# Edges placed for the weight matrix by TensorE products of one-hots in place of indirect stores

## The diff under test

`prepare` no longer stores edges for the weight matrix to HBM. VectorE counts the places as before, in other instructions (16-bit data, one scan over all classes, sums by halves). Then, for each of the 160 columns of 125 edges, it makes the one-hot of the place's low 7 bits and two scaled one-hots of its chunk number, and TensorE multiplies them into one PSUM accumulator of 128 x 440, which ends up holding for every place a code of source and target, and the weight. In every second column ScalarE does the scaling. Classes start at multiples of two chunks, so there are 220 chunks where there were 188, and `build_weights` looks its class up once for two chunks. The first norm moves from VectorE to ScalarE; the 14 pieces of feed-forward weights are quantised and turned in `mix_and_route` and no longer in `prepare`. The second sorting, for the attention, runs on VectorE between the columns.

```diff
-NCHUNK = (E + CLASSES * (P - 1)) // P
+PAIR = 2
+NPAIR = (E + CLASSES * (PAIR * P - 1)) // (PAIR * P)
+NCHUNK = NPAIR * PAIR
...
 def build_weights(nc, c, mix):
@@ PE
+                u = n // PAIR
-                if n % PACK == 0:
-                    pack = pe.value_load(c.chunk_pack[0:1, n // PACK:n // PACK + 1], min_val=0, max_val=CLASSES ** PACK - 1)
-                owner = (pack >> (5 * (n % PACK))) & (CLASSES - 1)
+                if n % (PAIR * PACK) == 0:
+                    pack = pe.value_load(c.pair_pack[0:1, u // PACK:u // PACK + 1], min_val=0, max_val=CLASSES ** PACK - 1)
+                if n % PAIR == 0:
+                    owner = (pack >> (5 * (u % PACK))) & (CLASSES - 1)
+                    first = bass.ds((owner & 7) * QW, QW)
+                    pe.wait_ge(zeroed, (owner >> 2) + 1)
+                    pe.sem_inc(tiles_awaited, 1)
                 pe.wait_ge(one_hots, n + 1)
-                pe.wait_ge(zeroed, (owner >> 2) + 1)
-                pe.sem_inc(tiles_awaited, 1)
-                pe.matmul(product[:, bass.ds((owner & 7) * QW, QW)], member[:, n % RING, :], source[:, n % RING, :],
+                pe.matmul(product[:, first], member[:, n % RING, :], source[:, n % RING, :],
                           start=False, stop=False, skip_group_check=True).then_inc(chunks, 1)
...
 def prepare(...)
@@ DVE
+            link(v.tensor_tensor(member, spread(class16[:], 1, CLASSES), number, ALU.is_equal))
+            link(v.tensor_tensor_scan(so_far[:].rearrange("p b j -> p (b j)"), continued.rearrange("p b j -> p (b j)"),
+                                      member.rearrange("p b j -> p (b j)"), 0.0, ALU.mult, ALU.add))
...
+            def columns(first, end):
+                for j in range(first, end):
+                    after(dve, moved, j - RING + 1)
+                    v.tensor_scalar(low_hot[:, j % RING, :], c.iota[0:EP, 0:P], low[:, j:j + 1], None, ALU.is_equal)
+                    if j % 2 == 1:
+                        v.tensor_scalar(high_hot[:, j % RING, 0, :], c.iota[0:EP, 0:NCHUNK], high[:, j:j + 1], None, ALU.is_equal
+                                        ).then_inc(plain_hots, 1)
+                    else:
+                        v.tensor_scalar(high_hot[:, j % RING, 0, :], c.iota[0:EP, 0:NCHUNK], high[:, j:j + 1], code[:, j:j + 1],
+                                        ALU.is_equal, ALU.mult)
+                        v.tensor_scalar(high_hot[:, j % RING, 1, :], c.iota[0:EP, 0:NCHUNK], high[:, j:j + 1], raw.weight[:, j:j + 1],
+                                        ALU.is_equal, ALU.mult).then_inc(hots, 1)
@@ PE
+            for j in range(EJ):
+                if j == TOTALS_AT:
+                    count_totals(nc, pe, c, k, EP, NT)
+                if j % 2 == 1:
+                    pe.wait_ge(scaled, j // 2 + 1)
+                else:
+                    pe.wait_ge(hots, j // 2 + 1)
+                pe.matmul(chunk_ps[:, 0:2 * NCHUNK], low_hot[:, j % RING, :], high_hot[:, j % RING, :, :].rearrange("p v n -> p (v n)"),
+                          start=(j == 0), stop=(j == EJ - 1)).then_inc(moved, 1)
+                if j >= LOCAL_FROM and (j - LOCAL_FROM) % LOCAL_EVERY == 0 and done < NT:
+                    turn(done)
+                    done += 1
@@ ACT
+            def scale_column(j):
+                act.wait_ge(plain_hots, j // 2 + 1)
+                nc.scalar.mul(high_hot[:, j % RING, 1, :], high_hot[:, j % RING, 0, :], raw.weight[:, j:j + 1])
+                nc.scalar.mul(high_hot[:, j % RING, 0, :], high_hot[:, j % RING, 0, :], code[:, j:j + 1]).then_inc(scaled, 1)
+            def normalise(t):
+                act.wait_ge(raw.x_loaded[t], 16)
+                nc.scalar.activation(scratch[:], c.x[:, t, :], ACT.Copy, accum_out=total[:, t:t + 1]).then_inc(summed, 1)
...
+                nc.scalar.activation(centred[:, t % 2, :], c.x[:, t, :], ACT.Identity, bias=away[:, t:t + 1]).then_inc(centres, 1)
+                act.wait_ge(centres, t + 1)
+                nc.scalar.activation(scratch[:], centred[:, t % 2, :], ACT.Square, accum_out=squares[:, t:t + 1]).then_inc(squared, 1)
...
+            for j in range(EJ):
+                if j % 2 == 1:
+                    scale_column(j)
+                if j >= LOCAL_FROM and (j - LOCAL_FROM) % LOCAL_EVERY == 0 and done <= NT:
+                    if done < NT:
+                        normalise(done)
+                    take_turned(done - 1)
+                    if done < NT:
+                        finish(done)
+                    done += 1
@@ POOL
-            for j in range(EJ):
-                pool.indirect_dma_start(out=chunk_rows, out_offset=bass.IndirectOffsetOnAxis(ap=chunk_address[:, j:j + 1], axis=0),
-                                        in_=chunk_row[:, j, :], in_offset=None).then_inc(sorted_rows, 16)
...
 def mix_and_route(...)
+    at_step = [range(s * (WIDE + THIN) // (NT + 2), (s + 1) * (WIDE + THIN) // (NT + 2)) for s in range(NT + 2)]
+    turned_ps = ps("weight_turned_ps", [P, KT // 2, P])
@@ SP, behind load_expert(sp, 0, ...)
+            for n, (w, b, rows) in enumerate(wide_tiles):
+                after(sp, turned, 2 * (n - 1))
+                sp.dma_start(raw_wide[0:rows, n % 2, :], (q_gate, q_up)[w][b * P:b * P + rows, :]).then_inc(wide_here[n % 2], 16)
...
@@ PE, at the end of each step
+                if 1 <= t:
+                    for n in at_step[t - 1]:
+                        turn_weight(n)
@@ DVE
-            pipeline(dve, NT, [(2, add_mixed), (2, lambda t, j, r: norm.vector(dve, t, j, moments=False)), (0, choose)])
+            for s in range(NT + 2):
+                for n in at_step[s]:
+                    quantise(n)
+                if s < NT:
+                    add_mixed(s, s % 2, s // 2)
+                    norm.vector(dve, s, s % 2, moments=False)
+                if s >= 2:
+                    choose(s - 2, s % 2, (s - 2) // 2)
```

More of the change, by code:

```diff
@@ L406, in scalar, with prepare @@
             self.nc.scalar.copy(target, self.turned_ps[:, half, :, :]).then_inc(self.taken, 1)
[L409 to L418, removed]
+def prepare(nc, c, raw, edge_rows, token_rows, mixing, spare):
+    RING = 8
+    LOCAL_FROM, LOCAL_EVERY, EARLY = 4, 8, 2
+    ROWS_AT, SCANS_AT, TOTALS_AT, PLACES_AT, OWNERS_AT = 24, 44, 50, 64, 84
@@ L455, in prepare @@
+        patterns = sem("class_patterns_ready")
+        step = sem("sorting_step")
+        other_step = sem("attention_order_step")
+        counted = sem("classes_counted")
+        class_totals = sem("class_totals_ready")
+        owners_counted = sem("pair_owners_counted")
+        owners_ready = sem("pair_owners_ready")
+        hots = sem("place_one_hots")
+        plain_hots = sem("plain_one_hots")
+        scaled = sem("one_hots_scaled")
+        moved = sem("edge_columns_moved")
         zeros_ready = sem("zeros_ready")
@@ L458, in prepare @@
         tokens_filled = sem("tokens_filled")
[L459 to L472, removed]
+        power_ready = sem("minus_half_ready")
+        summed = sem("mixing_summed")
+        averaged = sem("mixing_averaged")
+        centres = sem("mixing_centred_ready")
+        squared = sem("mixing_squared")
+        varied = sem("mixing_variance_ready")
+        inverted = sem("mixing_inverse_ready")
+        normal = sem("mixing_normal_ready")
+        turned = sem("mixing_turned")
+        taken = sem("mixing_taken")
         block = ctx.enter_context(nc.Block())
@@ L476, in _ @@
         def _(sp):
-            sp.wait_ge(empty_ready, 1)
+            sp.wait_ge(empty_ready, 2)
             sp.dma_start(edge_rows.rearrange("(p s) k -> p (s k)", p=P),
                          empty_edges[:].rearrange("p s k -> p (s k)")).then_inc(edges_filled, 16)
-            for n, (w, b, rows) in enumerate(wide_tiles):
-                after(sp, wide.done, n - 1)
-                sp.dma_start(raw_wide[0:rows, n % 2, :], (q_gate, q_up)[w][b * P:b * P + rows, :]).then_inc(wide_here[n % 2], 16)
@@ L483, in _ @@
[L483 to L492, removed]
@@ L497, in _ @@
         @block.tensor
         def _(pe):
-            count_totals(nc, pe, c, kc, EP, CLASSES)
-            pe.wait_ge(owners_counted, 1)
[L501 to L514, removed]
-                else:
-                    pe.wait_ge(thin.done, n - WIDE + 1)
-                    for b in range(FB):
-                        cols = min(P, FF - b * P)
-                        ins = pe.transpose(turned_ps[0:cols, n % 2, 0, b, :], level_thin[:, n % 2, b * P:b * P + cols], c.ident[:])
-                ins.then_inc(turned, 1)
-                if 1 <= n <= NT:
-                    norm.tensor(pe, n - 1, (n - 1) % 2)
@@ new lines, in turn @@
+            def turn(t):
+                pe.wait_ge(normal, t + 1)
+                for half in range(2):
+                    after(pe, taken, 2 * t + half - 1)
+                    for b in range(KT // 2):
+                        first = (half * (KT // 2) + b) * P
```

(135 more changed lines are left out.)

320 lines of the change are left out of this document (189 added, 131 removed).

## The computation

```python
# first half of the first layer: x is [1250, 1024], W is built from the edge list
W = jnp.zeros((1024, 1024)).at[row, col].add(nnz_weight)   # row = src or dst end of the edge
x = x + _layernorm(x) @ W.T + bias
# then: 8-expert layer (top 1), graph attention over all edges, feed-forward with
# blockwise 4-bit quantised weights (block 16) and activations
...
def fp4_quant_dequant(x):
    xb = x.reshape(x.shape[:-1] + (x.shape[-1] // 16, 16))
    scale = jnp.maximum(jnp.max(jnp.abs(xb), -1, keepdims=True) / 6.0, 1e-12)
    idx = jnp.searchsorted(_MID, jnp.abs(xb / scale))
    return (_GRID[idx] * jnp.sign(xb / scale) * scale).reshape(x.shape)
```

## Baseline

| | before |
|---|---|
| median of 3 runs | 1954.28 us (1953.42 to 1955.34) |
| the profiled execution's own time | 1956.16 us |
| its span in the profile | 1954.4 us |
| PE busy (matmul) | 1454.1 us (74%) |
| DVE busy | 1110.3 us (57%) |
| ACT busy | 445.9 us (23%) |
| POOL busy | 865.0 us (44%) |
| mean granted TensorE clock | 0.951 of full speed |

### Profiler output for the unedited kernel

The page is one execution under the profiler, slowest core; times in us unless marked ns, Lnnn a source line. Parts: engine busy times, 40 slices in busy tenths (PEclk is TensorE's granted clock), DMA queues, the critical chain, the costliest instruction groups (busy, mean ns, idle before and its releaser), DMA issues. The chain is left out here.

```text
span 1954.4 us, 24178 instructions
## 1 busy us (share of the span) xinstructions
PE 1454.1 (74%) x6464; PEld 830.9 (43%) x6465; DVE 1110.3 (57%) x2595; ACT 445.9 (23%) x1359; POOL 865.0 (44%) x981
## 2 busy tenths in 40 slices
PE   0021110888999849999999486799999999869998
PEld 0011110333355524444444265566666666535554
DVE  8955350777333301112111286788989889659895
ACT  0010100110000000000000121467666666601010
POOL 0678776000211026666661142777777777200000
PEclk9999999999999869999999798899999999789999
DMA  8021111000200076656640321221122224020001
GB/s 331 16 65 28 25 28 14 1 1 1 109 1 1 0 296 209 236 197 218 232 157 22 97 78 45 59 61 57 54 56 56 58 55 54 12 110 11 22 33 41
DMA packets 66428, 153.66 MB, mean 79 GB/s; under 512 B 20793, under 2 KB 32048, under 8 KB 66230
## 3 DMA queue, kind: packets, MB, share of 16 engines
q0 software_dynamic: 28160, 58.99, 12.2%
q1 hardware_dynamic: 21414, 62.74, 8.9%
q10 hardware_dynamic: 16784, 31.07, 4.5%
HBM read 117.24 MB, written 35.16 MB: 78 GB/s over the span
## 5 line engine op out<-in xcount | busy, mean ns | idle before, releaser
L642 POOL DMA_INDIRECT chunk_rows<-chunk_row,chunk_address x160 | 211.3, 1320 | 104.1 <-issue 104.1
L903 PE MATMUL hidden_ps<-ixing_and_expert_weights,token_turned 128*128 x544 | 238.2, 596 | 0.2
L1226 POOL DMA_INDIRECT left_of_edge<-left_rows,gather_index x200 | 192.9, 965 | 86.7 <-issue 47.2
L862 POOL DMA_INDIRECT edge_rows<-edge_row,source_i x160 | 189.4, 1184 | 48.8 <-issue 48.8
L1329 ACT ACTIVATE edge_value<-left_of_edge,edge_value 128x64 f32<-128x64 f32 x800 | 195.8, 336 | 0.1
L274 PE MATMUL mix_product<-chunk_source,chunk_member 128*128 128x256 f32 x376 | 130.4, 434 | 79.0 <-DVE chunk_source L260 70.2
L977 DVE TENSOR_TENSOR expert_hidden<-hidden_ps,expert_bias 128x512 f32<-128x512 f32 x17 | 11.8, 691 | 259.1 <-PE hidden_ps L903 259.1
L903 PEld LDWEIGHTS hidden_ps<-ixing_and_expert_weights,token_turned 128*128 128x128 f32 x544 | 102.7, 191 | 123.9 <-issue 123.9
L724 PE MATMUL node_product<-mix,ixing_and_expert_weights 128*128 128x512 f32 x320 | 140.4, 598 | 1.9 <-PEq L97 1.9
L1261 DVE TENSOR_REDUCE slot_best<-score_spread_ps 128x4 f32<-128x512 f32 x200 | 136.8, 685 | 5.9 <-PE score_spread_ps L1386 5.7
L1401 PE MATMUL message_ps<-left_of_edge,ident 128*128 128x256 f32 x400 | 125.0, 396 | 0.0
(11 more groups left out here) (319 smaller groups left out, 2468.0 us busy)
## 6 DMA issues: line engine op xcount, KB each, us to landing
ixing_and_expert_weights<-in_L_ffn_w SPq DMA_DIRECT2D x8, 4096.0 KB, 16.2
expert_weight<-in_L_ffn_w POOLq DMA_DIRECT2D x8, 2048.0 KB, 8.9
token_rows<-zeros ACTq DMA_DIRECT2D x17, 512.0 KB, 15.9
slot_token<-token_rows ACTq DMA_DIRECT2D x17, 512.0 KB, 3.7
expert_rows<-expert_result ACTq DMA_DIRECT2D x17, 512.0 KB, 2.8
x_nodes<-in_x SPq DMA_DIRECT2D x9, 512.0 KB
out<-x_nodes SPq DMA_DIRECT2D x9, 512.0 KB
expert_bias<-in_L_ffn_b SPq DMA_DIRECT2D x8, 512.0 KB, 18.2
```

The costliest lines, as they stand in the source:

```text
L642: pool.indirect_dma_start(out=chunk_rows, out_offset=bass.IndirectOffsetOnAxis(ap=chunk_address[:, j:j + 1], axis=0), in_=chunk_row[:, j, ...
L862: pool.indirect_dma_start(out=edge_rows, in_=c.edge_row[:, j, :], in_offset=None, out_offset=bass.IndirectOffsetOnAxis(ap=c.edge_address[: ...
L903: ins = pe.matmul(hidden_ps[:, j, cols], token_turned[:, j, k, :], weight1[:, buffer, k, cols], start=(k == 0), stop=(k == KT - 1))
L1226: pool.indirect_dma_start(out=left[:, j, k, :], out_offset=None, in_=left_rows, in_offset=bass.IndirectOffsetOnAxis(ap=index[:, j, k:k + 1 ...
```

## Measured

New time over old: 0.936, so faster.

The kernel takes 1827.95 us (median of 4 runs, 1827.01 to 1836.1) where it took 1954.81: a ratio of 0.936, interval 0.9333 to 0.9388. The profiled execution took 1827.89 us, its span is 1825.4 us. That is 127 us less, 57 more than forecast.

| block | before | after | difference |
|---|---|---|---|
| constants and preparation | 341.6 | 219.2 | -122.4 |
| weight build | 163.1 | 118.2 | -44.9 |
| mixing, up to the first expert product | 208.9 | 230.7 | +21.8 |
| experts, attention, feed-forward | 1240.8 | 1257.3 | +16.5 |
| span | 1954.4 | 1825.4 | -129.0 |

What follows compares the result with a forecast made beforehand. Three blocks in sequence, each with its own limit: GpSimd's stores bound the old preparation, VectorE the new column loop, TensorE the mixing. 1954 - 108 (preparation) + 3 (build) + 35 (mixing) = 1884 us, range 1850 to 1918.

Steps and rivals of the forecast that it cites:

- products in the place of GpSimd's indirect stores: Preparation: 160 columns of one-hots and products replace 160 indirect stores of 1.32 us each, which set the end until about 336 us.
- the weight build: Build after the preparation: 32 chunks more but fewer look-ups, put at 3 us more.
- The preparation: Block before the build: column loop of about 165 us, end near 228 us in place of 336, 108 us less.
- work that was said to hide behind the stores: Preparation, 57 to about 336 us: quantising of weights and the norm hide behind the stores, which set the end.
- The mixing block: Mixing: about 30 us for 72 transposes and single-PSUM-buffer waits, 5 us for first load and end; VectorE just fits.
- The rest: Experts, attention and feed-forward behind the mixing block: the forecast sum has no term for them.
- The slower way: Column loop at 1.6 us a column through semaphore round trips, mixing longer by quantising's full 90 us: about 2010 us; slower 0.05.

## Review

### Why the prediction was wrong

The direction was right, the size was not: 1884 us was forecast, 1828 measured, outside the range of 1850 to 1918. The main cause of the gain is the one that was named, products in the place of GpSimd's indirect stores: with only the stores put back the kernel took 1908.99 us, and its weight build began 95.4 us later (at 314.6 us and not at 219.2).

- **The step that failed: the weight build, put at 3 us more, took 45 us less (163.1 to 118.2).** The 3 us stood for 32 chunks more and fewer look-ups of a chunk's class, and no row was given for it. At the old pace 32 chunks are 27.7 us, so it left about 25 us for look-ups done once for two chunks; they gave 71.4. The old pace was set by neither engine's work. Before, a chunk took 0.867 us. VectorE's two one-hots start 0.20 and 0.32 us apart, 0.52 in all, and eight chunks' weight loads can follow each other in 3.3 us, about 0.42 each. The rest was TensorE's sequencer, which worked out each chunk's PSUM address in registers and loaded a packed word at every fourth chunk. With that arithmetic put back at every chunk and the load at every fourth the build took 189.6 us, 0.862 a chunk, and the kernel 1901.44. With the loads and waits but without the arithmetic it took 133.0, with the waits alone 118.5, and with the operands laid out in rows again 118.1. So the balance is: 32 more chunks +26.5, half the arithmetic -56.6, 27 loads fewer -14.8. This is the largest part of the miss. It was to be read in the profile before: VectorE waited 30.7 us for TensorE in the build, although TensorE was busy only 32.44 of 40 us, and between 345 and 500 us the weight loads were idle for 97.8 us with nothing to wait for ("issue"):

```profile
PEld mix_product L274 <- issue: 97.8, 179, 1.1
...
400.00:440.00 40.00, 32.44 (x95) 13.96 (x95) 28.62 (x96) 4.21 (x5) 0.00 (x0) 1.00 0.00 1
```

- **The preparation, forecast at 108 us less, gave 122.4.** That products replace the stores was right, but not which engine sets their pace. Forecast were 165 us: 126 for 160 columns at VectorE's 0.8 us each, the rest for the attention's sorting and ScalarE's norm, with TensorE below VectorE at 0.75. They took 162 us (54.2 to 215.9), limited first by ScalarE's norm and then by TensorE, which had 20.00 of 20.00 us busy late in the loop: there it takes 0.74 us a column (two weight loads, 0.37 us apart), where VectorE's one-hots of two columns take 1.24, so 0.62 each. Over the whole loop VectorE was busy 124 us, the attention's sorting included, and it waited 27.2 us for TensorE. So that 165 came so near 162 is in part luck. The term was 14 us short for two plain reasons: the block ended at 219 us and not at 228 (the loop began 3 us earlier, took 3 less, and the end behind it 3 less); and the old block was counted to its last store at 336, while reload and barrier lasted to 341.6.
- **What the prediction did not see in it: work that was said to hide behind the stores lengthened them.** In the run with the stores put back, where VectorE neither quantises nor normalises beside them, the last one began at 307 us and not at 334, and its weight build began 27.0 us earlier than in the kernel before; 18.8 of these are shorter stores, the rest shorter gaps between them and an earlier first one. In the kernel before, a store that began inside an elementwise pass of VectorE lasted until that pass had ended and about 1.05 us more (2.22 us for one begun 1.17 us before the end), and 1.17 to 1.26 us when VectorE was idle; the quantiser's passes cost 13.2 us in this way and the norm's 5.4. The page "Advanced Engine Details and Errata" of the Trainium skill, section VectorE Performance Modes, says that VectorE's second port to SBUF is shared with GpSimd, and that GpSimd's instructions and VectorE's two-port ones block each other. The trace agrees that such stores are blocked until a pass ends; which port it is, it does not show.
- **The mixing block, forecast at 35 us more, took 21.8 more.** TensorE was to pay 30 us for transposes and waits, and 5 were added for the first load and the end; the node products took 166.2 us from first to last where they took 155.2, 11 us more, and the tail after them another 11. VectorE filled its idle time with the quantising (36.25 of 40 us where it had 17.10) and only just fitted.
- **The rest was forecast at no change and took 16.5 us more.** Its code was not touched. In the attention VectorE stood still five times for about 3 us with nothing to wait for, each time where its loop jumps back, and an instruction queue moved 35 packets where it had moved 10. With 64 tiny instructions added on VectorE well ahead of the attention, the idle time fell from 15.4 to 1.0 us, the packets to 10, and the part after the mixing block to 1242.7 us; with the stores put back it was 1241.6. So the change made the loop lie elsewhere in VectorE's instruction stream; that parts of it were fetched again at each jump is what the packets suggest.
- **The slower way** that was named, 1.6 us a column through round trips among three engines, did not come: 162 us for 160 columns. Its sum was off besides: 91 us more for the loop and 55 more for the mixing block make 2030 us and not 2010.

### What to carry to other kernels

When a loop's pace is longer than the work of each engine in it, look at the sequencer of the engine that issues: register arithmetic and loads between two short products can cost more than the products, and sharing one result between two chunks pays even when it brings padding. Work on VectorE that seems to hide behind GpSimd's indirect stores may lengthen them, so price a removed stage by a run without its neighbours. After a change that alters an engine's instruction count, look at the loops behind it for idle time marked "issue" and at the instruction queue's packets; a few instructions more can move a loop back.

### What was not expected of the hardware

- A packed word loaded into a register by TensorE's queue held up the products by 0.55 us each (27 loads, 14.8 us), and one chunk's decoding by 0.51 us (110 of them, 56.6 us), though its instructions last only 32 to 67 ns each (medians); a wait and a count of semaphores at each of 110 more chunks cost nothing that shows.
- An unchanged loop lost 18 us by where it lay. The timeline of one such pause in the changed kernel, the last instruction before it and the first after:

```profile
1221.98 0.16 DVE L1486 TENSOR_SCALAR best_score<-new_best 128x4 f32 x1
...
1225.07 1.22 DVE L1516 TENSOR_REDUCE edge_score<-weighted_message 128x16 f32<-128x1024 f32 x1 [2.92 <-issue]
```

The page "Runtime: NRT & Kernel Launch" of the Trainium skill, section Instruction fetch mechanics, says that a taken branch to code outside the small window that is held makes the engine wait for a fetch. The trace agrees: five pauses of 2.9 to 3.4 us, 25 packets more on an instruction queue, and both gone after the shift. The loop is written out six groups of edges to a pass, and the two lines above are the last of a pass and the first of the next, so the pauses, about 60 us apart, are those of its five jumps back. Why the loop fitted before the change and not after it, stays open.
